# Attention with a row-maximum pass: one product of a step put ahead of the weight transposes

## What was changed

In each step, product 0 of `score_top` is issued right behind the logit products and ahead of the transposes of a weight quarter (`turn_unit`) and of the results (`turn_rows`). Product 1 stays behind them. The waits are the same.

```diff
                         if use:
                             score(g, o, s, 0)
                             score(g, o, s, 1)
+                        if make:
+                            score_top(n, i, u, s, 0)
                         if make and s in UNITS_A:
                             j = UNITS_A[s]
...
                         if use and s == 6:
                             turn_rows(g, 0, (unit_kept, UNITS * it + 6) if make else (rows_done, 2 * g))
                         if make:
-                            score_top(n, i, u, s, 0)
                             score_top(n, i, u, s, 1)
                         if s == 0 and end:
                             weigh(it - 2, i, STEPS - 1)
```

## The program it belongs to

```python
q = apply_axial_rope((x @ Wq).reshape(b, n, 32, 16), pos_map)
k, v = jnp.split(ctx @ Wkv, 2, axis=-1)
k, v = k.reshape(b, ctx_n, 32, 16), v.reshape(b, ctx_n, 32, 16)
k = apply_axial_rope(k, ctx_pos_map)
logits = jnp.einsum('bqhd,bkhd->bhqk', q, k) * scale
w = jax.nn.softmax(logits, axis=-1)
attn = jnp.einsum('bhqk,bkhd->bqhd', w, v)
```

## Where the time went without the edit

| what | value |
|---|---|
| median of 3 runs | 1588.36 us (1583.65 to 1588.66) |
| the profiled execution's own time | 1587.89 us |
| its span | 1586.2 us |
| TensorE matmul busy | 1315.7 us (83%) |
| VectorE busy | 970.1 us (61%) |
| ScalarE busy | 715.6 us (45%) |
| stretch 250 to 550 us (attention): TensorE, VectorE, ScalarE busy | 298.19, 224.19, 222.68 us |
| row maxima in the whole span (line 672) | 512, mean 685 ns; 130.0 us of VectorE's idle time ahead of them, all released by the products of line 733 |

### Profiler output for the unedited kernel

How to read it: one execution, slowest core, us unless ns; L and a number is a source line. 1 busy time by engine, 2 the same in 40 slices (tenths; PEclk the granted TensorE clock), 3 DMA queues, 4 the chain that set the end, 5 groups by cost and what they waited for, 6 DMA issues and landing times. The chain is left out here.

```text
span 1586.2 us, 26894 instructions
## 1 busy us (share of the span) xinstructions
PE 1315.7 (83%) x7520; PEld 941.2 (59%) x7521; DVE 970.1 (61%) x1886; ACT 715.6 (45%) x1280; POOL 537.3 (34%) x460
## 2 busy tenths in 40 slices
PE   5997999999999999589995448888878888888770
PEld 4785444444444444367773437777777777777760
DVE  5874677777777775366557954555555555555535
ACT  3332377777777778322220014444444444444420
POOL 2332121222222211221111014556555556655640
PEclk9998599999999999799998778999999899989995
DMA  5778778988999984453310135778778777777768
GB/s 191 204 202 223 190 189 230 212 213 226 218 211 222 217 222 126 148 177 122 113 68 20 54 100 140 168 165 176 173 170 185 177 171 170 170 162 172 149 97 318
DMA packets 177163, 272.09 MB, mean 172 GB/s; under 512 B 38048, under 2 KB 105632, under 8 KB 168896
## 3 DMA queue, kind: packets, MB, share of 16 engines
q1 hardware_dynamic: 142112, 184.70, 42.1%
q0 software_dynamic: 32672, 82.33, 26.0%
q10 hardware_dynamic: 2304, 4.20, 0.7%
HBM read 160.79 MB, written 109.84 MB: 171 GB/s over the span
## 5 line engine op out<-in xcount | busy, mean ns | idle before, releaser
L672 DVE TENSOR_REDUCE a_tops<-a_top_ps 128x1 f32<-128x512 f32 x512 | 329.5, 685 | 130.0 <-PE a_top_ps L733 130.0
L1507 POOL DMA_INDIRECT sums_scr<-e_y,row_sum x128 | 218.7, 1709 | 227.9 <-DVE e_y L1574 218.9
L626 ACT ACTIVATE a_probs<-a_logit_ps 128x1024 f32<-128x1024 f32 x256 | 257.5, 1023 | 72.1 <-PE a_logit_ps L743 70.8
L1605 PE MATMUL e_h_ps<-e_w_hi,e_xT_lo 128*128 x512 | 157.1, 307 | 96.8 <-DVE e_w_lo L1579 85.9
L733 PE MATMUL a_top_ps<-k_op,q_op 48*128 48x512 f32 x512 | 188.1, 524 | 3.1 <-DVE a_tops L672 3.1
L1528 ACT ACTIVATE e_relu<-e_h_ps 128x256 f32<-128x256 f32 x128 | 49.2, 384 | 301.7 <-PE e_h_ps L1607 301.7
L1605 PEld LDWEIGHTS e_h_ps<-e_w_hi,e_xT_lo 128*128 128x128 f32 x512 | 105.5, 206 | 114.3 <-issue 110.0
L1567 DVE TENSOR_TENSOR e_hT_lo<-e_turn_h,e_hT_hi 128x256 fp32r<-128x256 f32 x128 | 54.1, 422 | 187.8 <-ACT e_hT_hi L1535 187.8
L596 POOL TENSOR_TENSOR a_less_hi<-a_minus,a_one 4x512 fp32r<-4x512 f32 x32 | 33.0, 1030 | 360.8 <-ACT a_minus L632 360.8
L1607 PE MATMUL e_h_ps<-e_w_lo,e_xT_hi 128*128 x512 | 153.7, 300 | 0.0
L1606 PE MATMUL e_h_ps<-e_w_hi,e_xT_hi 128*128 x512 | 153.1, 299 | 0.0
(11 more groups left out here) (303 smaller groups left out, 2585.1 us busy)
## 6 DMA issues: line engine op xcount, KB each, us to landing
wt_scr<-a_w_turned SPq DMA_DIRECT2D x32, 1024.0 KB, 4.2
w_raw<-wt_scr SPq DMA_DIRECT2D x32, 1024.0 KB, 8.2
w_raw<-in_L_ffn_W SPq DMA_DIRECT2D x32, 512.0 KB, 4.7
a_w_raw<-in_L_ffn_W SPq DMA_DIRECT2D x32, 512.0 KB, 4.6
q_op<-qT_scr SPq DMA_DIRECT2D x192, 64.0 KB, 4.4
k_op<-kT_scr SPq DMA_DIRECT2D x192, 64.0 KB, 4.6
sums_scr<-m_zeros POOLq DMA_DIRECT2D x34, 256.0 KB, 2.6
p_x<-in_x SPq DMA_DIRECT2D x4, 1024.0 KB, 11.9
```

Of the source, the lines that this page charges most:

```text
L626: act.activation(probs[s % 2][:, 2 * slot:2 * slot + 2, :].rearrange("p j q -> p (j q)"), logit_ps[slot][:], ACT.Exp, scale=1.0 / math.sqr ...
L672: dve.reduce_max(tops[i][:, head, c:c + 1], top_ps[odd][:], AX.X).then_inc(top_found, 1)
L1507: pool.indirect_dma_start(out=sums_scr[b % 2], out_offset=bass.IndirectOffsetOnAxis(ap=row_sum[:, b:b + 1], axis=0), in_=y[b % DEEP][:], i ...
L1605: pe.matmul(out, lo, w_high_part, start=first, stop=False)
```

## A guess before measuring

The attention step was taken as bound by the loop through two VectorE maxima and product 1; later transposes delay product 1 by 0.26 us in 128 steps, 33 us, so 1588 + 33 = 1621 us, range 1602 to 1640.

## Measured

The edit cost 3.3% of the run time.

The kernel takes 1637.74 us (median of 4 runs, 1633.44 to 1645.26) against 1586.01 us (4 runs, 1582.33 to 1588.66): ratio 1.0333, 95% interval 1.0281 to 1.0385. It is 51.7 us slower. The profiled execution took 1641.57 us, its span 1639.9 us, against a span of 1586.2 us.

What follows compares the result with a forecast made beforehand.

Steps and rivals of the forecast that it cites:

- The loop: Attention step: product 2, two maxima on VectorE (1.29 us), product 1, weighing, product 2 again set the step of 3.30 us.
- Product 0 held by the first maximum: Moved product 0 needs only the first of two maxima, ending at about 423.75, so it goes at about 423.80.
- From product 0 to the transposes: After product 0, its load of 0.18 us, or 0.43 us as from product 1 to the weighing, before the transposes start.
- Its 128 steps: All 8 steps of 16 iterations have transposes at that place, each losing 0.13 to 0.38 us: 17 to 49 us.
- The gain on VectorE: Earlier product 0 saves VectorE 0.20 us ahead of its next pair of maxima, but that pair releases nothing on the loop.
- strongest way to the other side: Earlier pair releases product 3 and the next pair earlier; half of 0.20 us kept in 128 steps gives 1575 us.

## Afterwards

### Why the prediction was right, and which term was mis-sized

**The cause.** The change made the kernel 51.7 us slower (1637.74 against 1586.01 us) because the product that it moved forward waits for a row maximum, and TensorE, in order, held the transposes of the weights behind it, and product 1 behind those: product 1 came 2.29 us after product 2 instead of 1.88 us, and the rest of the step follows product 1. (A step has four products for the row maxima, 0 to 3; product 0 is the one moved.) With the moved product in a PSUM bank of its own and without its wait for a maximum of the step, the same order took 1582.5 us, against 1633.9 us with the bank and the wait and 1582.9 us with the bank and the order of before; these three leave out one of four logit products of a step.

**The loop.** The prediction took the step to be set by a loop: product 2, two maxima on VectorE, product 1, weighing (the product with the values), product 2, with logit products, transposes and product 0 in the shadow of the two maxima. This holds in the step that it read. Before, product 1 came 1.88 us after product 2, released by VectorE, and the step was 3.30 us. In the step read of each of the six kernels, the weighing follows product 1 by 0.42 or 0.43 us and the next product 2 by about 1.0 us more.

**Product 0 held by the first maximum.** The prediction had product 0 released by the first of the two maxima. It was predicted at 1.24 us after product 2 and came at 1.27 us.

**From product 0 to the transposes.** This is the term that was mis-sized. The prediction took 0.18 us (a load) to 0.43 us (as from product 1 to the weighing) and went on with the middle. The trace shows 0.43 us in the steps read: a load of 0.18 us and then 0.24 or 0.25 us before the first load of the transposes. With it the prediction's own sum is 1.27 + 0.43 + 0.59 = 2.29 us for product 1, 0.41 us later than before, and 128 x 0.41 = 52 us; it said 33 us. The measured time is inside its range, 1602 to 1640 us, near the upper end. That 52 us comes so close to 51.7 is in part luck. Over four steps the loss was 0.39 us a step, and four steps near the start of the attention, in which the granted clock rose to 1.00 before and not yet after the change, lost 4.8 us, which the prediction did not consider. Its 128 steps are also a few too many: in the first two groups three steps have no transposes at that place, so 125 have them, about 1 us less.

On that gap the Trainium skill (TensorEngine Tiling (Array Packing), section Key Properties) says that a change of the tiling mode, not just of the tile, drains TensorE. The rows agree with it: behind product 0, on 48 rows, the transposes on 128 rows start after 0.24 or 0.25 us of idle loads, while product 0 behind a logit product on 50 rows follows after less than 0.1 us (420.35 + 0.42 to 420.82, with the wait gone). No run here separates the drain from other reasons for the gap.

**The gain on VectorE.** The prediction said that product 0's maximum would start 0.20 us earlier and that nothing on the loop is released by it. Both were so: three maxima run in a row, 1.97 us. The run with a bank of its own and no wait shows it best, since nothing is lost there: it has this gain in full and its time is 0.4 us from the same kernel with the old order. The prediction's strongest way to the other side, half of the 0.20 us kept in each step, thus gave nothing.

**Why two small things made a large one.** The wait by itself, added to the kernel before with nothing moved, cost 11.0 us (1599.0 against 1588.0 us). The new order by itself cost nothing (1582.5 against 1582.9 us, with one logit product of four left out). Together they cost 51 us. Before, product 1 had about 0.4 us of slack: product 0 went 1.50 us after product 2, and product 1 waited for VectorE to 1.88 us. In the step read, the wait alone moved the transposes by 0.44 us and used that slack up, with 0.06 us over; product 0 then needed no room of its own, as it went together with product 1. The slack is not the same in every step: over four steps the wait cost 0.65 us, half of it in the one in which VectorE divides the results ahead of its maxima. The order alone fitted in: it moved the transposes by 0.23 us. Both together moved them by 0.79 us and product 1 by 0.41 us.

**What stays open.** That ScalarE's later copies of the transposed weights cost something was not tested apart. In the run with a bank of its own and no wait the transposes were 0.22 us later than before, after the change 0.79 us; in between, with the wait added and nothing moved, they were 0.44 us later, and the kernel lost 11.0 us in all. In the trace after, the loads of the weighing waited for the exponentials for 2.2 us in 300 us, which leaves little for it:

```profile
L756 PEld LDWEIGHTS a_av_ps<-a_probs,a_v_ones 128*32 128x32 f32 x596 | 11.8, 108 | 18.0 <-issue 15.8 <-ACT a_probs L626 2.2
```

The share of the granted clock is open too: at the start of the attention it rose from 0.50 to 1.00 by 200 us before and by 215 us after the change, and the four steps around that rise lost some 3 us more than four steps at 0.39 us would (an estimate: 4.8 - 4 x 0.39).

Also, the runs with a bank of its own leave out one of four logit products. With the old order that moved nothing (the transposes at 0.90 against 0.91 us, the step 3.30 us in both). But product 0 right behind all four may come later than behind three; product 1 had up to 422.11 - 421.37 - 0.59 = 0.15 us of slack there.

### What to carry to other kernels

Before an instruction is moved forward on an engine that runs in order, ask what it waits for: its wait moves with it and now holds all that it was put ahead of, here transposes that could have run in the gap. Here the work without a wait belonged into the gap ahead of the wait, and the product that waits behind that work. To start a product earlier, take away its reason to wait first. The Trainium skill (Perfetto Trace Analysis, section Optimizing Tensor Performance) advises rotating independent products through different PSUM banks. Here the bank alone, with the wait kept, took nothing off the loss (1633.9 us), while the bank and the wait dropped took off all 51 us, in a kernel with one logit product fewer. It won nothing over the old order, since the moved product's earlier maximum releases nothing on the loop.

### What the runs showed of the hardware that was not expected

A product for the maxima right behind the logit products moved the transposes by only 0.23 us (1.13 against 0.90 us after product 2, both with a bank of its own), while the same product with a wait ahead of it took 0.43 us from its load to the first load of the transposes. What a product cost in this order depended on what stood next to it.
